# Forming the low parts of the second half's gated values on GpSimd instead of VectorE

## The chip, the cores and the metric

One core of a Trainium2 chip. The metric is the device time of one execution in microseconds (us), the median over runs. The program is one launch that takes its inputs from HBM and writes its output there.

## The reference

A block on x of shape 4 x 256 x 512 (1024 tokens): layer norm, then causal attention with 32 heads of 16 and one shared key and value head, and beside it a gated feed-forward layer with low-rank additions. Cut to what matters here:

```python
xn = layernorm(x)
s = softmax_causal((xn @ wq) @ (xn @ wk).T / 4) @ (xn @ wv) @ wo      # 32 heads, one k and v
h1 = xn @ w1.T + 2 * (xn @ A1.T) @ B1.T                               # hidden size 1376
h3 = xn @ w3.T + 2 * (xn @ A3.T) @ B3.T
g = silu(h1) * h3                                                     # the gated values
f = g @ w2.T + 2 * (g @ A2.T) @ B2.T
out = x + s * silu(f)
```

All is float32.

## The kernel before

**Split operands.** Matmuls run in a rounded float32 type. To keep accuracy, an operand is held as a high part (a rounded copy, made by ScalarE) and a low part (operand minus high part). A product is then three passes: high x high, high x low, low x high. So each weight tile and each tile of activations is followed by one subtraction of 128 x 512 that forms its low part. Weights get theirs on GpSimd (`split_low`, L1205 to L1210).

**Tiles.** The hidden size is padded to `HT` = 11 tiles of 128. The tokens are in two halves of 512. The gated values lie in `g` (128 x 11 x 1024). A `gsplit` step (half, k) stands for tile k of one half: ScalarE copies the high part into a ring of four entries (L968 to L976), which uses the buffer `w13`, then GpSimd or VectorE subtracts to form the low part, as `low_on_pool(half, k)` says (L75 to L77). VectorE does it at L1153 to L1159 and counts on semaphore `g_lo`; GpSimd does it at L1261 to L1267 and counts on `g_lo_pool`. ScalarE may write entry n once TensorE is through with entry n - 4.

**The order.** `plan()` (L85 to L189) writes out one list of steps by hand. Every engine walks through this list and executes what it has to do at each step, so the list fixes the program order of each engine; engines meet only in semaphores. The feed-forward steps are interleaved with the 16 attention units (exponentials, masks, sums, the turn of the output), whose masks of exponentials run on GpSimd (L1248 to L1260).

**The down projection.** `ffn2` (half, k, pair, crossed), L799 to L825, is one step of six matmuls (64 rows each); four such steps use one tile k. At L806 to L809 TensorE waits for the low part of the tile that the step reads. `gsplit` of tile k + 2 stands behind the first step of tile k, so it is listed two tiles, eight steps, ahead of its use.

**The end of the list.** When the attention units are through, `rest` (L180 to L185) is what is left of the down projection of the second half, from the middle of its tile 5. To three of its groups further work is added: two splits of `wo` (high part on ScalarE, low on GpSimd) and two `osplit` of the first half, again two and two, and then the four `osplit` of the second half. `osplit` splits the attention output: ScalarE L977 to L985, GpSimd L1268 to L1272. With the second half's tiles called (1, k), the list from (1, 7) on holds these splits in this order: (1, 7); wo 0, wo 1, osplit (0, 0), (0, 1); (1, 8); wo 2, wo 3, osplit (0, 2), (0, 3); (1, 9); osplit (1, 0) to (1, 3); (1, 10). The last eight steps of `ffn2` are reordered by L129 and L130: three of tile 9, the first of tile 10, the fourth of tile 9, then three of tile 10. The list goes on with the gates of the second half (`gate`, tanh on ScalarE, product on VectorE L1165), and the output projection `wo` (L827 to L837), whose result `fin` (VectorE, L1167 to L1183) multiplies and adds to x.

Of the kernel before, what the change touches and what calls it, by code (L numbers as in the profile page):

```python
# [19 lines left out]
HT = -(-HID // P)  # L20
# [29 lines left out]
PER_SLOT = 13  # L50

PV_IN = {16: 3}
LOW_ON_POOL = range(HT)

MERGE_IN = {0: (8, 7), 1: (9, 1), 2: (12, 1), 3: (12, 6), 4: (13, 7), 5: (14, 7)}
MAX_AT, MROW_AT, PV_AT, EXP_AT = (0, 3, 5), 11, 9, (9, 11, 12)
# [18 lines left out]
def low_on_pool(half, k):  # L75

    return half * HT + k in LOW_ON_POOL  # L77

# [1236 lines left out]
```

## Time and profile before

| | us |
|---|---|
| median of 3 runs | 317.18 (316.54 to 317.37) |
| profiled execution | 317.15 |
| its span in the profile | 315.4 |
| TensorE busy | 307.6 (98%) |
| VectorE busy | 214.3 (68%) |
| GpSimd busy | 134.7 (43%) |
| ScalarE busy | 124.7 (40%) |

Engines are named as in the profile: PE is TensorE's matmuls, PEld its weight loads, DVE VectorE, ACT ScalarE, POOL GpSimd. A row of a timeline has the start in us from the span's start, the duration in us, engine, line, operation, output and inputs, shape and count; a count over 1 means that instructions which follow one another on an engine are put together. In brackets stands how long the engine was idle before and what ended that. Instructions of one engine overlap by some hundredths of a us, and matmuls by more, as they are pipelined; the ends of matmuls are modelled. `w` is the program's name of the buffer that holds the ring of gated values, `stack` holds the parts of `wo` at the end, `qsplit`, `kst`, `ust` and `wq_s` those of the attention output.

### The profile page before, as it was taken

What the parts mean: (1) busy time and instruction counts of PE and PEld (TensorE: products, weight loads), DVE (VectorE), ACT (ScalarE), POOL (GpSimd) and SP (SyncE); (2) the same over time, 40 slices, a digit from 0 to 9 for tenths busy, and PEclk for the clock granted to TensorE, in tenths of its full rate; (3) what the DMA queues carried; (4) which work ended last, traced back from release to release, by engine and by line L of the source; (5) the groups of instructions that cost most, each with busy time, mean ns of one, the idle gap of its engine ahead of it and who ended that gap; (6) DMA issues with size and microseconds to landing.
All of it is one profiled execution on the core that took longest, in us unless ns stands there. A gap on an engine that the chain in (4) does not pass through costs nothing.

```text
span 315.4 us, 6969 instructions
## 1 busy us (share of the span) xinstructions
PE 307.6 (98%) x2583; PEld 242.6 (77%) x2583; DVE 214.3 (68%) x766; ACT 124.7 (40%) x203; POOL 134.7 (43%) x132
## 2 busy tenths in 40 slices
PE   8999899999999999999999999999899999999996
PEld 4877688979777786878788688878678768687885
DVE  7995857745696968387796828798685673462544
ACT  3555434225325351624415162636526265642000
POOL 2633751406124182565214134648687212794000
PEclk9999999999999999999999999999999999999999
DMA  7958292202610622093072107313622000220122
GB/s 254 359 188 129 62 182 78 68 0 57 112 37 23 120 54 67 15 185 109 2 118 53 36 3 120 94 59 78 129 70 67 4 4 0 69 66 2 67 102 101
DMA packets 15561, 26.33 MB, mean 83 GB/s; under 512 B 2292, under 2 KB 3412, under 8 KB 15528
## 3 DMA queue, kind: packets, MB, share of 16 engines
q1 hardware_dynamic: 15528, 25.89, 33.9%
q8 instruction: 21, 0.34, 0.5%
q14 instruction: 12, 0.10, 0.1%
HBM read 16.63 MB, written 2.10 MB: 59 GB/s over the span
## 4 chain that ended last, share of the span: by engine, by line
PE 91%; DVE 4%; DMA 2%; SPq 1%; issue 1%; ACT 1%; DVEq 0%
PE bank L713 37%; PE bank L822 19%; PE bank_pair L790 5%; PE bank_pair L601 4%; PE bank_pair L602 4%; PE bank_pair L603 4%; PE bank_pair L777 3%; PE bank_pair L741 2%; PE bank_pair L774 2%; PE bank_pair L794 2%; PE bank_pair L748 2%; PE bank L722 2%; PE bank_pair L634 1%; DMA ust<-g 1%; SPq L520 1%
## 5 line engine op out<-in xcount | busy, mean ns | idle before, releaser
L713 PE MATMUL bank<-xsplit,w 64*128 64x512 f32 x1056 | 139.2, 392 | 0.0
L713 PEld LDWEIGHTS bank<-xsplit,w 64*128 64x128 f32 x1056 | 103.1, 185 | 13.4 <-issue 1.1
L1122 DVE CUSTOM_DVE_ANT_0 bank_pair<-bank_pair,mask 128x256 f32<-128x256 f32 (+1 forms) x256 | 82.8, 391 | 28.9 <-PE bank_pair L741 27.6
L1257 POOL TENSOR_SCALAR_AFFINE_SELECT p<-p 128x512 f32<-128x512 f32 (+1 forms) x48 | 37.9, 793 | 102.9 <-ACT p L966 102.7
L966 ACT ACTIVATE p<-bank_pair 128x1024 f32<-128x1024 f32 x48 | 48.3, 1025 | 58.7 <-PE bank_pair L774 57.4
L822 PE MATMUL bank<-w,xsplit 64*128 64x512 f32 x336 | 41.9, 390 | 0.3 <-PE bank L822 0.3
L1209 POOL TENSOR_TENSOR w<-raw,w 128x512 fp32r<-128x512 f32 x22 | 28.3, 1293 | 21.6 <-ACT w L876 21.3
L822 PEld LDWEIGHTS bank<-w,xsplit 64*128 64x128 f32 x336 | 32.2, 185 | 6.8 <-issue 1.5
L1122 DVE DVE_READ_ACCUMULATOR2_ANT rowmax<- 128x1 f32 x256 | 35.8, 140 | 0.0
L948 ACT ACTIVATE g<-bank 128x512 f32<-128x512 f32 x22 | 13.2, 598 | 49.8 <-PE bank L722 49.8
L1103 DVE SCALAR_TENSOR_TENSOR g<-g,bank 128x512 f32<-128x512 f32 x22 | 15.1, 685 | 15.2 <-ACT g L948 15.2
L822 PE MATMUL bank<-w,wq_s 64*128 64x512 f32 x192 | 24.7, 391 | 0.0
L822 PEld LDWEIGHTS bank<-w,wq_s 64*128 64x128 f32 x192 | 18.2, 185 | 3.4 <-DVE g L1165 0.4
L1145 DVE STREAM_TRANSPOSE turned<-bank_pair 128x512 f32<-128x512 f32 x16 | 11.4, 712 | 9.8 <-PE bank_pair L794 9.7
L790 PE MATMUL bank_pair<-p,vext 128*32 128x512 f32 x128 | 17.0, 605 | 0.0
L976 ACT CAST w<-g 128x512 fp32r<-128x512 f32 x22 | 13.4, 617 | 7.3 <-PE bank L822 7.1
L1158 DVE TENSOR_TENSOR w<-g,w 128x512 fp32r<-128x512 f32 x11 | 11.1, 1027 | 6.8 <-ACT w L976 6.7
L1106 DVE SCALAR_TENSOR_TENSOR g<-g,bank 128x512 f32<-128x512 f32 x22 | 15.1, 687 | 0.8
L1266 POOL TENSOR_TENSOR w<-g,w 128x512 fp32r<-128x512 f32 x11 | 14.1, 1289 | 2.9 <-ACT w L976 2.9
L741 PEld LDWEIGHTS bank_pair<-kst,stack 48*128 48x128 f32 x128 | 13.0, 185 | 2.6 <-issue 0.9
L777 PE MATMUL bank_pair<-stack,kst 50*128 50x512 f32 x64 | 14.4, 439 | 0.0
L741 PE MATMUL bank_pair<-kst,stack 48*128 48x256 f32 x128 | 13.5, 281 | 0.5 <-DMA stack<-qsplit 0.5
(122 smaller groups left out, 415.4 us busy)
## 6 DMA issues: line engine op xcount, KB each, us to landing
stack<-qsplit SPq DMA_DIRECT2D x48, 128.0 KB, 4.5
raw<-in_w13T SPq DMA_DIRECT2D x22, 256.0 KB, 4.7
raw<-in_w2T SPq DMA_DIRECT2D x11, 256.0 KB, 2.8
g<-in_x SPq DMA_DIRECT2D x8, 256.0 KB, 4.3
raw<-in_xT SPq DMA_DIRECT2D x8, 256.0 KB, 2.8
outT<-p SPq DMA_DIRECT2D x7, 256.0 KB, 2.0
raw<-in_wq SPq DMA_DIRECT2D x4, 256.0 KB, 4.6
stack<-mrow SPq DMA_DIRECT2D x64, 4.0 KB
```

What stands on the lines that cost most here:

```text
L713: mm = pe.matmul(bank[2 * half + w][:, :], w13[rows, t % 2, w, w_part, c * P:(c + 1) * P], x_parts(c, half)[m_part][rows], start=not strai ...
L741: mm = pe.matmul(aux(step, e)[:, n * SEQ:(n + 1) * SEQ], st[rows, 2 * k + n, b2 * SEQ + P:b2 * SEQ + 2 * P], kst[rows, kcol:kcol + SEQ], s ...
L777: mm = pe.matmul(aux(step, e), kst[rows, kcol:kcol + P], st[rows, 2 * k - 2:2 * k, b2 * SEQ:(b2 + 1) * SEQ], start=True, stop=True)
L790: pe.matmul(ps[32 * j:32 * j + 32, :], vext[:, kt, :], p0[:, j // 2, :, j % 2, :], start=True, stop=False)
L822: mm = pe.matmul(bank[d][:, :], w[w_part][rows, d * P:(d + 1) * P], m[m_part][rows], start=(k, crossed, w_part, m_part) == (0, False, 0, 0 ...
L966: nc.scalar.activation(out, aux_both(step)[:, :, :], ACT.Exp, scale=SCORE_SCALE).then_inc(exp_done, 1)
L1103: link(nc.vector.scalar_tensor_tensor(out=g_src(half, t), in0=g_src(half, t), scalar=1.0, in1=bank[2 * half][:, :], op0=ALU.add, op1=ALU.m ...
L1106: nc.vector.scalar_tensor_tensor(out=g_src(half, t), in0=g_src(half, t), scalar=0.5, in1=bank[2 * half + 1][:, :], op0=ALU.mult, op1=ALU.m ...
L1122: last = nc.vector.tensor_tensor_reduce(out=scores, in0=scores, in1=m, scale=1.0, scalar=-3.0e38, op0=ALU.add, op1=ALU.max, accum_out=out)
L1209: nc.gpsimd.tensor_tensor(split_dst(entry, 1), split_src(entry), split_dst(entry, 0).bitcast(F32), ALU.subtract).then_inc(w_lo, 1)
L1257: nc.gpsimd.affine_select(out=v, in_=v, compare_op=ALU.is_ge, fill=0.0, base=0, pattern=[[0, nh], [1, P]], channel_multiplier=-1).then_inc ...
L1266: nc.gpsimd.tensor_tensor(g_entry(half, k, 1), g_src(half, k), g_entry(half, k, 0).bitcast(F32), ALU.subtract).then_inc(g_lo_pool, 1)
```

## The change

The set of `gsplit` entries whose low part is formed on GpSimd grows from the first 11 (the first half of the tokens) to all 22. VectorE then forms none. The list of steps, ScalarE's copies, the buffers and TensorE's matmuls are the same; for the second half TensorE waits on `g_lo_pool` in place of `g_lo`.

```diff
 PV_IN = {16: 3}
-LOW_ON_POOL = range(HT)
+LOW_ON_POOL = range(2 * HT)
```

## Rows read from the trace of the kernel before

**Rows 1.** Page, part 1: busy us, share of span, instructions.

```profile
PE 307.6 (98%) x2583; PEld 242.6 (77%) x2583; DVE 214.3 (68%) x766; ACT 124.7 (40%) x203; POOL 134.7 (43%) x132
```

**Rows 2.** Page, part 4: chain that ended last, by engine.

```profile
PE 91%; DVE 4%; DMA 2%; SPq 1%; issue 1%; ACT 1%; DVEq 0%
```

**Rows 3.** Waits of TensorE, whole run, then its weight loads from 240: total, times, longest.

```profile
PE bank_pair L842 <- DVE oT L1029: 1.5, 1, 1.5
...
PE bank_pair L774 <- DVE raw L1086: 0.8, 1, 0.8
...
PEld bank L822 <- DVE g L1165: 0.4, 1, 0.4
```

**Rows 4.** Timeline of TensorE from 240: start, duration, line, tiles, count.

```profile
255.59 1.06 PE L790 MATMUL bank_pair<-p,vext 128*32 128x512 f32 x8
...
272.36 16.66 PE L822 MATMUL bank<-w,xsplit 64*128 64x512 f32 x144
289.17 0.96 PE L822 MATMUL bank<-w,xsplit 64*128 64x512 f32 x6 [0.15 <-PE bank L822]
290.07 0.50 PE L601 MATMUL bank_pair<-kst,stack 128*128 128x512 f32 x1
```

**Rows 5.** Instructions of L1158 and L1266: count, ns min/median/max, first and last start.

```profile
L1158 DVE TENSOR_TENSOR w<-g,w x11: 650/707/1782, 247.6 to 279.6; 128x512 fp32r<-128x512 f32 x11
...
L1266 POOL TENSOR_TENSOR w<-g,w x11: 1277/1291/1300, 203.3 to 244.4; 128x512 fp32r<-128x512 f32 x11
```

**Rows 6.** Timeline of GpSimd from 190.

```profile
252.70 0.64 POOL L1257 TENSOR_SCALAR_AFFINE_SELECT p<-p 128x512 f32<-128x512 f32 x1 [0.62 <-ACT p L966]
254.13 0.64 POOL L1257 TENSOR_SCALAR_AFFINE_SELECT p<-p 128x512 f32<-128x512 f32 x1 [0.80 <-ACT p L966]
...
264.38 0.64 POOL L1257 TENSOR_SCALAR_AFFINE_SELECT p<-p 128x512 f32<-128x512 f32 x1 [0.52 <-ACT p L966]
...
270.28 2.53 POOL L1209 TENSOR_TENSOR stack<-raw,stack 128x512 fp32r<-128x512 f32 x2 [3.83 <-ACT stack L876]
272.76 2.75 POOL L1271 TENSOR_TENSOR qsplit<-oT,kst 128x512 fp32r<-128x512 f32 x2
...
278.88 3.44 POOL L1271 TENSOR_TENSOR qsplit<-oT,ust 128x512 fp32r<-128x512 f32 x2
282.28 5.04 POOL L1271 TENSOR_TENSOR wq_s<-oT,wq_s 128x512 fp32r<-128x512 f32 x4
```

**Rows 7.** Timeline of ScalarE from 235.

```profile
252.52 0.61 ACT L976 CAST w<-g 128x512 fp32r<-128x512 f32 x1
...
264.21 0.61 ACT L976 CAST w<-g 128x512 fp32r<-128x512 f32 x1
...
265.64 1.33 ACT L976 CAST w<-g 128x512 fp32r<-128x512 f32 x2
269.06 0.62 ACT L976 CAST w<-g 128x512 fp32r<-128x512 f32 x1 [2.10 <-PE bank L822]
...
278.91 0.62 ACT L976 CAST w<-g 128x512 fp32r<-128x512 f32 x1
```

**Rows 8.** Timeline of VectorE from 240.

```profile
273.54 0.81 DVE L1149 TENSOR_TENSOR on<-turned,rden 128x256 f32<-128x256 f32 x1
...
274.75 6.42 DVE L1158 TENSOR_TENSOR w<-g,w 128x512 fp32r<-128x512 f32 x4
```

**Rows 9.** Chain of waits in order of time, around 224: start, duration, what.

```profile
224.07 0.09 issue
224.16 0.50 PE bank_pair L774 x2
```

**Rows 10.** Timeline of TensorE at the start, line L842.

```profile
1.52 5.60 PE L842 MATMUL bank_pair<-oT 128*128 128x512 f32 x8 [1.52 <-DVE oT L1029]
...
8.03 1.03 PE L842 MATMUL bank_pair<-oT 128*128 128x256 f32 x4
```

**Rows 11.** Stretches: busy by engine, then PEclk (granted clock), DMA share, GB/s.

```profile
285.00:290.00 5.00, 4.84 (x42) 3.54 (x38) 0.99 (x2) 1.09 (x2) 2.32 (x2) 1.00 0.01 3
```

## The prediction

> **What bounds the kernel now.** I read four views, in this order. First the busy shares of the page: TensorE has work in 98% of the span, VectorE in 68% and GpSimd in 43% [rows 1]. Then the chain that ended last: 91% of it is TensorE [rows 2], so the reader should look for nothing but what makes TensorE wait. Third the waits: TensorE waits little. After the start, where it waits 1.5 us for the first memset, its longest wait for another engine is 0.8 us, and in the last 75 us one weight load waits 0.4 us for a gate of VectorE [rows 3]. No matmul waits for a low part of a gated value, on either engine. Fourth the timelines of the last 65 us, where all the moved work lies. TensorE's down projection of the second half ends in one unbroken run: 144 matmuls, 24 steps of six, from 272.36, then one more step at 289.17, then the output projection at 290.07 [rows 4]. The run lasts 16.66 us by that row, the pipelined end of the last matmul included (0.05), so one step is 16.61 / 24 = 0.692 us.
>
> So TensorE is the bound, and an edit off TensorE costs nothing until it makes a step of this run wait. The question is whether a low part comes later than the step that reads it.
>
> **What is removed.** VectorE loses 11 subtractions of 128x512, with a median of 0.71 us and up to 1.78 [rows 5]. None is on the chain of waits, so by itself this gives 0. Where could relief show? The only VectorE wait of TensorE in the last 75 us is the 0.4 us for a gate (L1165) [rows 3], and that gate had started behind ScalarE's tanh, not behind a low part. I cost the relief at 0, with -0.4 as its bound below. The last four removed (6.42 us together from 274.75) ran beside GpSimd, and both engines were slow there: GpSimd took 3.44 for two subtractions, 1.72 each, where four without company took 5.04, and VectorE 1.6 each [rows 6, 8]. That mutual slowing goes away.
>
> **What is added.** GpSimd gets the 11 subtractions, with a median of 1.29 us each [rows 5]. Back to back they start every 1.25 us: (5.04 - 1.29) / 3 [rows 6]. The change adds no semaphore and no DMA; ScalarE's copies and TensorE's waits keep their places. What moves is the place in a queue: each low part now stands in GpSimd's program order, behind masks and weight splits.
>
> *The first seven, (1,0) to (1,6).* Here GpSimd is mostly idle. The tightest place is (1,1): it goes between the two last masks of unit 14, and these gate the matmuls at 255.59 [rows 4]. GpSimd's mask at 252.70 takes 0.64 and its successor can start 0.60 later, at 253.30; ScalarE's high part of (1,1) ends at 252.52 + 0.61 = 253.13 [rows 6, 7]. So (1,1) runs from 253.30 and the next instruction can start at 254.55. The last mask, whose exponential is there by 254.13, moves from 254.13 to 254.55 and ends at 255.19 [rows 6]. TensorE needs it at 255.59: cover 0.4 us, cost 0. If the cover fails, the price is up to the 0.4 us by which the mask moved. (1,0), (1,2) and (1,3) have several us. The next place is (1,4), (1,5), (1,6): GpSimd is free of unit 15's middle mask at 264.38 + 0.64 = 265.02, the high part of (1,4) is there at 264.21 + 0.61 = 264.82, those of (1,5) and (1,6) by 265.64 + 1.33 = 266.97 [rows 6, 7]. Three subtractions and the last mask take 3 x 1.25 + 0.60 = 4.35, to 269.37, which is 0.4 us before the next part begins; cost 0.
>
> *The last four and what stands between them.* By the list of steps GpSimd now runs, from (1,7): (1,7), two splits of wo, two of the attention output's first half, (1,8), two of wo, two of the first half, (1,9), four of the second half, (1,10). That is 16 subtractions of one size, where before it was 12, from 270.28 to 287.32 [rows 6]. All inputs but the first come early: ScalarE has the last high part at 278.91 [rows 7], and VectorE's last piece of the attention output stands ahead of its low parts at 274.75 [rows 8]. So the chain is GpSimd's alone:
> - it starts when ScalarE has (1,7): 269.06 + 0.62 = 269.68 [rows 7], and 0.09 later for the release. That figure is from another wait, the 0.09 us between VectorE's end and the matmul that it released [rows 9]: 269.77;
> - the sixteenth starts 15 x 1.25 = 18.75 later, at 288.52, and takes 1.29: 289.81;
> - one thing of VectorE still runs beside it, the L1149 multiply at 273.54, which took 0.81 there [rows 8]; its neighbours on GpSimd were lengthened by 0.03 and 0.22 (2.75 for two, 2.50 undisturbed) [rows 6], part of that by a low part that is now gone. I take 0.1, between 0 and 0.4: 289.91;
> - the release: 290.00.
>
> When does TensorE want it? In the order of steps the first use of (1,10) is the 21st of the 24: 272.36 + 20 x 0.692 = 286.20. So TensorE stands for 290.00 - 286.20 = 3.80 us. TensorE executes in order, so the three other steps of that run, the single step behind it and the whole output projection wait behind that one step; nothing lies behind it that could use the time.
>
> (1,9) is the eleventh: 269.77 + 10 x 1.25 + 1.29 + 0.1 + 0.09 = 283.75, and it is wanted at the 18th step, 284.12. Cover 0.4 us, so cost 0; were it late, the delay would be taken off the later stall, not added to it. (1,8) has 4 us. The splits of wo and of the attention output come at most about 2 us later than before, the last at 288.5, and the projection that reads the second half's comes some 11 us after the first matmul of the projection at 290.07; no cost. The DMA queue: SyncE waits for wo's low parts before it loads the residual tiles of the second half, which stand over 20 us ahead of their use; no cost. After the stall everything to the end runs on TensorE as before, so none of it is won back.
>
> A rule that speaks against the change: GpSimd takes 1.29 us where VectorE took 0.71 [rows 5], 1.8 times. The Trainium skill ("GPSIMD Engine Reference", section 3.1) says that elementwise work belongs on VectorE and has the two-input operation 1.96 times slower on GpSimd; by that ratio 16 would take an estimated 16 x 1.39 = 22.2 us instead of 20.0, and the time would be 323.1. The trace has the duration itself, so it decides.
>
> **Sum.** 0 (relief) + 0 (first seven) + 3.80 (the last one late), against the profiled execution's 317.15 us, of which 315.4 are the span: 317.15 + 3.8 = 320.95, or 321.0. That execution lies 0.03 below the median of the runs (317.18). Own range of this case: with starts every 1.24 and no disturbance 269.77 + 18.6 + 1.29 + 0.09 = 289.75, a stall of 3.55; with 0.4 of disturbance and the first cover lost by 0.4, a stall of 4.5. Three runs spread from 316.54 to 317.37. So 320.2 to 321.9.
>
> **The rivals.**
>
> *The clock falls in the stall.* A stall of 3.8 us is longer than any in the trace, where the longest wait for another engine after the start is 0.8 [rows 3] and the granted clock is 1.00, 2.4 GHz, also around the gap of the last stage [rows 11]. The one stretch that hints at a price is the start: the warm-up's 3584 columns (six instructions of 512, two of 256) took 5.60 us from 1.52, where 1024 columns of the same line took 1.03 from 8.03 [rows 10], so 3.6 would have done, and 2.0 us were lost. The page's clock line shows 9 tenths or more in every slice, the start too, so the row doesn't prove that it was the clock. If TensorE came back at 1.2 GHz for as long as that, the time is 321.0 + 2.0 = 323.0. The Trainium skill ("TensorE: Matmul & The Clock Gate", section on HAM oscillation) tells of kernels in which waits for data bring the halved clock back; no run here shows it. For it speaks the length of the stall, against it that no row shows a fall.
>
> *GpSimd stays as slow as in the last stage.* If each of the sixteen took the 1.72 us of [rows 6], the chain would end at 269.77 + 16 x 1.72 = 297.3, and the time would be 317.15 + 11.1 = 328.2. Against it: those rows lie beside VectorE's low parts, which are gone, and later subtractions of the same size are back at 1.25. A part of this (some 1 to 3 us) is more likely than all.
>
> *The other side: the last low part is in time.* It needs the sixteen to end by 286.1, hence a start every 1.00 us instead of 1.25; at 1.06 the stall would be 0.9 us and within the measurement. Then only the relief remains, 0 to -0.4: 316.75 to 317.15, not slower. Against it: no subtraction of this size in the trace took under 1.27 [rows 5]. The same time comes out if the order of the list is not the order that I read. That the change doesn't do what it says I rule out: the condition holds for all 22 entries.
>
> **How the numbers follow.** Forecast 321.0 with a chance of 0.74; the clock falls (about 323.0) 0.12; GpSimd slower or a cover lost by more (322 to 328) 0.06; in time or nearly (316.7 to 318) 0.08. The range takes the first case whole and most of the second: 320.2 to 323.4, which leaves out under 2 in 10. About 0.3%, 0.95 us, is what a measurement of this kernel can tell from no change. Faster by more than that has no mechanism with a price: 0.02. Within it: 0.06. Slower: 0.92.
>
> **What would show it.** In the profile after: no low part on VectorE, 22 on GpSimd; GpSimd unbroken from about 269.8 to 290 in subtractions of 1.29; among TensorE's waits a new one for GpSimd's low part, one time, 3.6 to 4.5 us, between 286 and 290; the run of 144 matmuls cut after its twentieth step; the output projection at about 293.9; granted clock 1.00 behind the stall. I am wrong if TensorE waits at 255.6 or 284.1 too, if steps behind the stall take more than 0.69 us, or if GpSimd's chain ends early enough that the wait is under 1 us.

## The result, and the profile after

The changed kernel takes 323.55 us, the median of 4 runs (322.48 to 324.91), against 316.86 (316.40 to 317.37) for the kernel before: a ratio of 1.020, interval 1.0165 to 1.0235. The forecast was 321.0 in a range up to 323.4; the direction is as forecast, the time 2.5 us longer than the likeliest case and 0.15 us above the range. The profiled execution took 322.48 us, span 320.7, which is 5.3 us more than the span before.

The page's part 1 of the changed kernel, against [rows 1], and its part 4, against [rows 2]:

```profile
PE 308.3 (96%) x2583; PEld 242.6 (76%) x2583; DVE 204.4 (64%) x755; ACT 124.7 (39%) x203; POOL 146.7 (46%) x143
```

```profile
PE 83%; POOL 6%; DVE 4%; DMA 2%; SPq 1%; ACT 1%; issue 1%; POOLq 0%; DVEq 0%; ACTq 0%
```

VectorE has lost 9.9 us of work and GpSimd has won 12.0. GpSimd is busy for only 46% of the span, yet it now has 6% of the chain that ended last, where it had none. In the part that the change touches, the waits of TensorE have one row that [rows 3] hasn't (another new one, 0.9 us at L613, lies at 7 us, far ahead of it):

```profile
PE bank L822 <- POOL w L1266: 3.7, 1, 3.7
...
PE bank_pair L774 <- DVE raw L1086: 0.9, 1, 0.9
```

One wait, 3.7 us, on L1266, the low part of a gated value. Its place is in the timeline of TensorE, against [rows 4] (start, duration, line, operation, count):

```profile
255.12 1.06 PE L790 MATMUL bank_pair<-p,vext 128*32 128x512 f32 x8
...
271.91 13.94 PE L822 MATMUL bank<-w,xsplit 64*128 64x512 f32 x120
289.53 4.24 PE L822 MATMUL bank<-w,xsplit 64*128 64x512 f32 x24 [3.68 <-POOL w L1266]
293.92 1.21 PE L822 MATMUL bank<-w,xsplit 64*128 64x512 f32 x6 [0.15 <-PE bank L822]
295.05 0.50 PE L601 MATMUL bank_pair<-kst,stack 128*128 128x512 f32 x1
```

The run that was 144 matmuls long is cut after 120, which are 20 steps of six. The next four steps start at 289.53, behind the wait. The matmuls that depend on the last mask of unit 14 (255.12) and the long run (271.91) start 0.47 and 0.45 earlier than in [rows 4], as everything in this stretch does, and the run is whole up to its twentieth step; so neither the masks nor (1,9) came late. GpSimd's timeline, against [rows 6]:

```profile
252.83 1.30 POOL L1266 TENSOR_TENSOR w<-g,w 128x512 fp32r<-128x512 f32 x1
254.08 0.64 POOL L1257 TENSOR_SCALAR_AFFINE_SELECT p<-p 128x512 f32<-128x512 f32 x1
...
269.31 1.30 POOL L1266 TENSOR_TENSOR w<-g,w 128x512 fp32r<-128x512 f32 x1 [0.39 <-ACT w L976]
270.57 2.53 POOL L1209 TENSOR_TENSOR stack<-raw,stack 128x512 fp32r<-128x512 f32 x2
273.06 2.74 POOL L1271 TENSOR_TENSOR qsplit<-oT,kst 128x512 fp32r<-128x512 f32 x2
275.76 1.30 POOL L1266 TENSOR_TENSOR w<-g,w 128x512 fp32r<-128x512 f32 x1
277.02 2.55 POOL L1209 TENSOR_TENSOR stack<-raw,stack 128x512 fp32r<-128x512 f32 x2
279.52 2.54 POOL L1271 TENSOR_TENSOR qsplit<-oT,ust 128x512 fp32r<-128x512 f32 x2
282.02 1.29 POOL L1266 TENSOR_TENSOR w<-g,w 128x512 fp32r<-128x512 f32 x1
283.28 4.98 POOL L1271 TENSOR_TENSOR wq_s<-oT,wq_s 128x512 fp32r<-128x512 f32 x4
288.21 1.26 POOL L1266 TENSOR_TENSOR w<-g,w 128x512 fp32r<-128x512 f32 x1
```

From (1,7) at 269.31 to the end of (1,10) at 288.21 + 1.26 = 289.47 GpSimd is never idle: sixteen subtractions in 20.16 us. The last thing to read is the clock in the stretches around the restart (busy us of PE, PEld, DVE, ACT and POOL, then the granted clock):

```profile
286.00:288.00 2.00, 0.00 (x0) 0.00 (x0) 0.00 (x0) 0.00 (x0) 2.00 (x2) 1.00 0.00 0
288.00:290.00 2.00, 0.47 (x4) 0.43 (x6) 0.00 (x0) 0.00 (x0) 1.47 (x2) 1.00 0.00 0
290.00:292.00 2.00, 2.00 (x18) 1.58 (x16) 0.00 (x0) 0.00 (x0) 0.00 (x0) 0.77 0.00 0
292.00:294.00 2.00, 1.85 (x12) 0.97 (x8) 0.85 (x2) 1.09 (x2) 0.00 (x0) 0.50 0.00 0
294.00:296.00 2.00, 2.00 (x10) 1.44 (x11) 0.65 (x2) 0.84 (x2) 0.00 (x0) 0.88 0.00 0
296.00:298.00 2.00, 2.00 (x11) 1.62 (x10) 1.08 (x2) 0.25 (x1) 0.00 (x0) 1.00 0.00 0
```

While TensorE stands, and for the first part of its new work, 1.00 is granted. Then the clock is at its lower level, 1.2 GHz (0.50 in the whole stretch from 292 to 294), and the stretch from 296 has 1.00 again.

The 5.3 us add up from four landmarks of the two executions (start of the long run, restart, first matmul of the output projection, end of the span). Up to the long run: 271.91 against 272.36, -0.45. From there to the 21st step: 289.53 - 271.91 = 17.62 against 286.20 - 272.36 = 13.84, +3.78. From the 21st step to the output projection: 295.05 - 289.53 = 5.52 against 290.07 - 286.20 = 3.87, +1.65. From there to the end: 320.7 - 295.05 = 25.65 against 315.4 - 290.07 = 25.33, +0.32. Sum: 5.30. This execution is the fastest of the four, and the medians are 6.7 us apart. The repeat of this kernel below was profiled in an execution near its median (323.26 us): there the same four parts are +0.19, +3.79, +1.79 and +0.33, 6.1 in all. So the wait and what follows it are nearly the same in both, and most of the 0.8 between the two lies ahead of the long run.

### The profile page after: what moved, and what is told of

It is laid out like the page before. It is cut to its first block, busy times and chain, and to the rows that moved or that the text cites. A ratio compares the mean times of both kernels' runs of the same rounds, so it can differ in the third digit from the quotient of the medians.

```text
span 320.7 us, 6969 instructions
## 1 busy us (share of the span) xinstructions
PE 308.3 (96%) x2583; PEld 242.6 (76%) x2583; DVE 204.4 (64%) x755; ACT 124.7 (39%) x203; POOL 146.7 (46%) x143
## 4 chain that ended last, share of the span: by engine, by line
PE 83%; POOL 6%; DVE 4%; DMA 2%; SPq 1%; ACT 1%; issue 1%; POOLq 0%; DVEq 0%; ACTq 0%
PE bank L713 37%; PE bank L822 13%; PE bank_pair L790 4%; PE bank_pair L601 4%; PE bank_pair L603 4%; PE bank_pair L602 4%; PE bank_pair L777 3%; PE bank_pair L741 2%; PE bank_pair L774 2%; POOL w L1266 2%; PE bank_pair L748 2%; PE bank_pair L794 2%; PE bank L722 2%; POOL stack L1209 2%; POOL wq_s L1271 2%; PE bank_pair L634 1%
## 5 line engine op out<-in xcount | busy, mean ns | idle before, releaser
L822 PE MATMUL bank<-w,xsplit 64*128 64x512 f32 x336 | 43.7, 401 | 4.0 <-POOL w L1266 3.7
L822 PEld LDWEIGHTS bank<-w,xsplit 64*128 64x128 f32 x336 | 33.4, 190 | 11.1 <-POOL w L1266 4.6
L1122 DVE DVE_READ_ACCUMULATOR2_ANT rowmax<- 128x1 f32 x256 | 36.5, 142 | 0.0
L1266 POOL TENSOR_TENSOR w<-g,w 128x512 fp32r<-128x512 f32 x22 | 28.5, 1303 | 5.4 <-ACT w L976 5.4
L1103 DVE SCALAR_TENSOR_TENSOR g<-g,bank 128x512 f32<-128x512 f32 x22 | 15.1, 685 | 14.7 <-ACT g L948 14.6
L1165 DVE SCALAR_TENSOR_TENSOR g<-g,bank 128x512 f32<-128x512 f32 x8 | 5.1, 684 | 23.0 <-ACT g L992 23.0
L1106 DVE SCALAR_TENSOR_TENSOR g<-g,bank 128x512 f32<-128x512 f32 x22 | 15.1, 687 | 0.8
```

Of the source, the lines that this page charges most:

```text
L822: mm = pe.matmul(bank[d][:, :], w[w_part][rows, d * P:(d + 1) * P], m[m_part][rows], start=(k, crossed, w_part, m_part) == (0, False, 0, 0 ...
L1103: link(nc.vector.scalar_tensor_tensor(out=g_src(half, t), in0=g_src(half, t), scalar=1.0, in1=bank[2 * half][:, :], op0=ALU.add, op1=ALU.m ...
L1106: nc.vector.scalar_tensor_tensor(out=g_src(half, t), in0=g_src(half, t), scalar=0.5, in1=bank[2 * half + 1][:, :], op0=ALU.mult, op1=ALU.m ...
L1122: last = nc.vector.tensor_tensor_reduce(out=scores, in0=scores, in1=m, scale=1.0, scalar=-3.0e38, op0=ALU.add, op1=ALU.max, accum_out=out)
L1266: nc.gpsimd.tensor_tensor(g_entry(half, k, 1), g_src(half, k), g_entry(half, k, 0).bitcast(F32), ALU.subtract).then_inc(g_lo_pool, 1)
```

## The experiments

The theory: the whole loss comes from one low part, (1,10), which stands last in GpSimd's queue; it costs the wait itself, and on top of it the clock that falls behind the wait. The rivals: the slower subtraction costs something at each of the eleven places; the extra beyond the wait is not the clock. All kernels below were timed in two sets, each on one chip and beside the kernel before, which took 317.16 us in both sets.

**The changed kernel once more**, as the base of the others.

> The changed kernel again, beside the three others on the same chip: a wait of 3.7 us for (1,10) in each profile, a granted clock of 0.5 for some us behind it. Theory that both prices come in every execution: 322 to 325 us, no execution near 321. If the clock falls in some executions only: some near 321.

323.31 us (322.73 to 323.97), ratio 1.0195 (1.0171 to 1.0219); the profile has the same wait of 3.7 us, and the same fall:

```profile
288.00:290.00 2.00, 0.00 (x0) 0.00 (x0) 0.00 (x0) 0.00 (x0) 2.00 (x2) 1.00 0.00 0
290.00:292.00 2.00, 1.82 (x12) 1.44 (x14) 0.00 (x0) 0.00 (x0) 0.13 (x1) 0.72 0.00 0
292.00:294.00 2.00, 2.00 (x12) 1.58 (x10) 0.00 (x0) 0.14 (x1) 0.00 (x0) 0.50 0.00 0
```

In all nine executions of this kernel, four and five, the mean granted clock was 0.989 to 0.995, and none was near 321. The two profiled ones show the fall behind the wait; for the other seven the mean clock and the time speak for it. So both prices came in all nine.

**(1,10) ahead of the four last splits.** The list of steps gets the four `osplit` of the second half behind it:

```diff
-    rest[8] += [("osplit", 1, o) for o in range(4)]
+    rest[8] += [("osplit", 1, o) for o in range(0)]
+    rest[10] += [("osplit", 1, o) for o in range(0, 4)]
```

> The changed kernel with the four splits of the attention output's second half listed behind (1,10) instead of ahead of it; all 22 low parts stay on GpSimd. Theory (one low part late by its place in GpSimd's queue): (1,10) is now the twelfth subtraction of the chain and ends near 269.8 + 11 x 1.25 + 1.29 = 284.8, before TensorE wants it at 286.2; no wait for a low part, clock 1.00, 317 us, ratio 1.00 within 0.3%. Rival (GpSimd's slower subtraction costs for each of the eleven, or the masks come late): most of the loss stays, 320 us or more.

317.65 us, ratio 1.0019 (1.0004 to 1.0034). The run is whole again, and (1,10), the second of the pair at 284.29, ends at 286.83:

```profile
274.18 16.66 PE L823 MATMUL bank<-w,xsplit 64*128 64x512 f32 x144
```

```profile
281.76 2.56 POOL L1272 TENSOR_TENSOR qsplit<-oT,ust 128x512 fp32r<-128x512 f32 x2
284.29 2.54 POOL L1267 TENSOR_TENSOR w<-g,w 128x512 fp32r<-128x512 f32 x2
286.78 5.03 POOL L1272 TENSOR_TENSOR wq_s<-oT,wq_s 128x512 fp32r<-128x512 f32 x4
```

TensorE wants it at 274.18 + 20 x 0.692 = 288.02, so there are 1.2 us to spare. All 22 low parts are on GpSimd here, each as slow as in the changed kernel, and nearly all of the loss is gone: the rival of eleven small costs falls. What costs is the place in GpSimd's queue. The starts in these rows are 1.8 us later than in [rows 4] for a reason outside the change: the profiled execution is the slowest of the twelve (319.34; the others took 317.13 to 318.35). In it TensorE stood 1.50 us for a transfer until 33.90 (0.52 in the kernel before), and the granted clock was 0.58 from 34 to 36 and 0.56 from 36 to 38.

**Only (1,10) back on VectorE.**

```diff
-LOW_ON_POOL = range(2 * HT)
+LOW_ON_POOL = range(2 * HT - 1)
```

> The changed kernel with only (1,10) formed on VectorE, the other ten of the second half on GpSimd. Theory: VectorE has it near 279.8, no wait, 317 us, ratio 1.00 within 0.3%; relief of VectorE from ten subtractions gives 0 to -0.4 us. Rival (eleven small costs): ten elevenths of the loss stay, about 322 us.

317.95 us, ratio 1.0024 (1.0011 to 1.0036). One entry out of eleven carries the loss. VectorE is relieved of ten subtractions and nothing is won by that; both this kernel and the one above lie some 0.2% over the kernel before, which is a loss that I had not forecast. A part of it shows in the timelines of TensorE and GpSimd of this kernel, and the rest lies at the end (below):

```profile
272.90 17.01 PE L822 MATMUL bank<-w,xsplit 64*128 64x512 f32 x144
```

```profile
280.51 3.00 POOL L1271 TENSOR_TENSOR qsplit<-oT,ust 128x512 fp32r<-128x512 f32 x2
283.48 1.28 POOL L1266 TENSOR_TENSOR w<-g,w 128x512 fp32r<-128x512 f32 x1
```

VectorE's one subtraction (1.00 us from 280.10) overlaps GpSimd's pair at 280.51, which takes 3.00 in place of the 2.54 of the changed kernel. So (1,9) ends at 283.48 + 1.28 = 284.76, a little behind the 284.66 (272.90 + 17 x 0.692) at which its step is due, and the run takes 17.01 in place of 16.66.

**Only (1,10) on GpSimd**, from the other side:

```diff
-LOW_ON_POOL = range(HT)
+LOW_ON_POOL = [*range(HT), 2 * HT - 1]
```

> The kernel before with only (1,10) moved to GpSimd; the ten others of the second half stay on VectorE. The queue theory: (1,10) stands behind the twelve subtractions of before (they ended at 287.32, here some 0.4 earlier, as VectorE has one low part less beside them), so it ends near 288.1 and TensorE waits about 2.0 us: 319.2 us with a clock of 1.00, about 321 if the clock falls. Rival (many small costs of eleven moved subtractions): one eleventh of the loss, 317.7 us.

320.39 us (319.70 to 321.33), ratio 1.0099 (1.0067 to 1.0132); half of the whole loss with one subtraction moved out of eleven. The wait is 1.8 us, as the chain is shorter. The profiled execution has a clock of 1.00 behind it, but the six executions fall into two groups: three of 319.7 to 319.9 with a mean clock of 1.000, three of 320.9 to 321.3 with 0.995. So at this length the clock falls in some executions and in others not, 1.3 us apart.

**Spare matmuls in place of the idle.** TensorE works while it waits:

```diff
 def ffn2(step):
     ...
+    if (half, k, pair, crossed) == (1, HT - 1, 0, False):
+        pe.wait_ge(o_turned, UNITS)
+        pe.wait_ge(exp_done, 3 * UNITS)
+        for _ in range(FILL):
+            pe.matmul(bank_pair[1][:, 1], split_dst(("w2", k - 1), 0)[:, 0:P],
+                      g_entry(half, k - 1, 0), start=True, stop=True)
     if low_on_pool(half, k):
         pe.wait_ge(g_lo_pool, pool_no["gsplit", half, k] + 1)
```

With `FILL` = 15:

> The changed kernel with 15 spare matmuls of 128x128 by 512 columns (15 x 0.23 = 3.5 us, their result is not used) ahead of the step that waits for (1,10), so that TensorE works while the low part is late. Theory (the idle of 3.7 us is what makes the granted clock fall): the low part is as late as in the changed kernel, the idle is about 0.2 us, granted clock 1.00 behind it, 317 + 3.7 = 320.7 us, 1.5 to 4 us less than the changed kernel. Rival (the clock falls for another reason, or the extra over 3.7 us is not the clock): as the changed kernel, 322.5 to 325 us.

321.64 us (321.55 to 321.92), ratio 1.014 (1.0121 to 1.0159): 1.67 us less than the changed kernel beside it, though the low part comes as late. Timeline of TensorE and the stretches behind the restart:

```profile
272.40 13.94 PE L829 MATMUL bank<-w,xsplit 64*128 64x512 f32 x120
286.27 3.72 PE L811 MATMUL bank_pair<-w,xsplit 128*128 128x512 f32 x15
290.10 3.01 PE L829 MATMUL bank<-w,xsplit 64*128 64x512 f32 x24
293.27 0.96 PE L829 MATMUL bank<-w,xsplit 64*128 64x512 f32 x6 [0.15 <-PE bank L829]
```

```profile
290.00:292.00 2.00, 1.90 (x16) 1.60 (x18) 0.00 (x0) 0.00 (x0) 0.04 (x1) 1.00 0.00 0
292.00:294.00 2.00, 1.84 (x16) 1.11 (x14) 0.89 (x2) 1.09 (x2) 0.00 (x0) 1.00 0.00 0
```

The 24 matmuls behind the wait take 3.01 us here and 4.24 in the changed kernel, and the clock stays at 1.00. This separates the two prices: the lateness, and the idle TensorE that loses its clock. Against the 320.7 that I expected it is 0.9 long; in the profile the restart is 3.86 late by the long run's start (290.10 - 272.40 = 17.70 against 13.84), and the rest are the small terms below.

**Less idle.** The same with `FILL` = 7, so the same lateness with half of the idle:

> The changed kernel with 7 spare matmuls (1.6 us, their result is not used) ahead of the step that waits for (1,10): the low part is as late as in the changed kernel, but the idle of TensorE is about 2 us instead of 3.7. If it is the length of the idle that makes the clock fall and 2 us don't do: clock 1.00, about 321.3 us as with 15 spare matmuls. If 2 us do: 322.5 us or more.

322.15 us (321.57 to 323.65), ratio 1.0152 (1.0118 to 1.0185): between the two expectations. In the profiled execution the idle was 1.9 us and the clock fell:

```profile
290.00:292.00 2.00, 1.43 (x8) 1.19 (x10) 0.00 (x0) 0.00 (x0) 0.51 (x1) 0.74 0.00 0
292.00:294.00 2.00, 2.00 (x12) 1.50 (x12) 0.00 (x0) 0.00 (x0) 0.00 (x0) 0.50 0.00 0
```

Two of its six executions have a mean clock of 0.994, four of 0.999 or 1.000. So my reading that 2 us do or don't was too simple: at this length the clock falls in some executions and not in others.

**Shorter waits.** Three or two of the four splits ahead of (1,10), the others behind it:

```diff
-    rest[8] += [("osplit", 1, o) for o in range(4)]
+    rest[8] += [("osplit", 1, o) for o in range(3)]
+    rest[10] += [("osplit", 1, o) for o in range(3, 4)]
```

> The changed kernel with three of the four splits of the second half's attention output ahead of (1,10) and one behind it. The queue theory: (1,10) comes one subtraction earlier, so TensorE waits 3.7 - 1.25 = 2.45 us. If the clock falls with any stall of this kind: about 317.2 + 2.45 + 1.7 = 321.3 us. If only with a longer one: 319.6 us and a clock of 1.00.

> The changed kernel with two splits ahead of (1,10) and two behind it. The queue theory: a wait of 3.7 - 2.5 = 1.2 us. Clock falling with any stall: about 317.2 + 1.2 + 1.7 = 320.1 us; only with a longer one: 318.4 us and a clock of 1.00.

Three ahead: 321.46 us (320.46 to 321.82), ratio 1.0128 (1.0097 to 1.0158), and the clock low in four of six executions. Two ahead: 319.15 us (318.64 to 320.07), ratio 1.0061 (1.0039 to 1.0082), and the clock low in none of nine. The restart in each:

```profile
288.87 4.50 PE L823 MATMUL bank<-w,xsplit 64*128 64x512 f32 x24 [2.47 <-POOL w L1267]
```

```profile
287.22 3.01 PE L823 MATMUL bank<-w,xsplit 64*128 64x512 f32 x24 [1.25 <-POOL w L1267]
```

The wait goes 3.7, 2.5, 1.25 with one split less ahead each time, a step of 1.2 us, which is the pitch of GpSimd's subtractions. That is the queue theory in a row of three. The same 24 matmuls take 4.50 us with the low clock and 3.01 without.

## Why the prediction was right, and where it failed

- **Relief of VectorE, 0.** Right: no gain in the kernel with ten subtractions less on VectorE (ratio 1.0024), nor in the one with eleven less.
- **The first seven low parts, 0.** Right in the changed kernel's trace: (1,1) ran from 252.83, the last mask of unit 14 followed at 254.08, and TensorE's matmuls started in their place.
- **The chain of sixteen.** Forecast 20.14 us from the start of (1,7) to the end of (1,10), 269.77 to 289.91; measured 20.16. The rival in which GpSimd keeps the 1.72 us of the stage before is out: without VectorE's low parts it took 1.25 for each. The estimate of 22.2 us for the sixteen is out by the same rows; that its 323.1 lies near the measured time is chance. In the forecast's 20.14 two small misses cancel: the multiply of VectorE put the next subtraction back by 0.20 instead of 0.1, and the last five subtractions took 0.10 less.
- **The lateness.** Forecast 3.80, measured 3.78, of which 3.68 is the wait itself. (1,9) was in time, as forecast.
- **The step that failed: no price for the clock in the likeliest case.** I had the fall as a rival at 323.0 with a chance of 0.12, as no row of the trace before showed one. By the mean clock it came in nine executions of nine. It shows in the signs that I had named: the clock behind the stall was 0.50 and not 1.00, the four steps behind it took 4.24 us where four times 0.69 is 2.8, and the output projection began at 295.05 and not at 293.9. The row that I had was a wait of 0.8 us; it could not speak for one of 3.7, and the kernel with waits of 1.25 in which the clock stayed shows that short waits tell nothing of long ones. The Trainium skill's page "TensorE: Matmul & The Clock Gate" (section on HAM oscillation), which I had named beside that rival, says that waits for data bring the halved clock back; the traces agree (0.50 from 292 to 294), and the time by that rule, 323.0, is the nearer one. The price that I had given the rival was near: 2.0 from the slow start; measured 1.65 between restart and output projection (0.19 of it comes with any restart, below), and 1.67 between the medians with and without spare matmuls. That nearness is luck as far as the trace goes: in the kernel before the granted clock is 1.00 in each microsecond of that start, so the row isn't shown to be the same effect.
- **Small terms that I left out.** A restart without the fall also costs: with the clock at 1.00 the steps from the restart to the output projection took 4.06 us (290.10 to 294.16 with 15 spare matmuls, and the same with two splits ahead) against 3.87 unbroken, +0.19. And from the first matmul of the output projection to the end of the span it is 25.6 to 25.7 us in all the profiled kernels with all 22 low parts on GpSimd, 25.3 in the kernel before, in the one with (1,10) on VectorE and in the one with only (1,10) on GpSimd. The 0.3 us lie behind VectorE's last instruction. From its end (313.22 in the kernel before) to the end of the device time 3.93 us pass in the kernel before and 4.19 to 4.37 in all the changed ones; where the span isn't longer, the time outside it is (2.19 us with (1,10) on VectorE, 2.00 with only (1,10) on GpSimd, 1.75 before). So each of these kernels pays 0.26 to 0.44 us there, and the cause of that stays open. With (1,10) ahead it is 0.37 of the 0.49 between the medians. With (1,10) on VectorE it is 0.44, and with the 0.35 of the longer run that makes the 0.79 between the medians; but these parts come from one profiled execution each.

The kernel with (1,10) ahead is the best of the variants with all low parts on GpSimd, and the kernel before is still the faster one. Nothing in the runs points to a gain from unloading VectorE here, as VectorE is not what TensorE waits for.

## What to carry to other kernels

An engine that is 43% busy can still be the wrong place for one more instruction: what counts is its place in the queue behind which the bound engine waits, so walk the queue of the new engine from its last free moment to the instruction with the nearest deadline, as here 16 x 1.25 us against 16.4. If that instruction is late, look first whether it can be listed ahead of work with a later deadline; moving four splits behind it took nearly the whole loss away. And price a wait of TensorE as the wait plus the clock: here 3.7 us of idle cost 5.4 up to the output projection, and 1.25 us of idle cost no clock in nine executions.

## What the runs showed that I had not expected

- The clock did not fall during the idle. In the changed kernel 1.00 was granted through the whole wait, 285.8 to 289.5, and the fall came only when TensorE was at work again: in half-microsecond stretches 1.00 up to 291.0, and 0.56 in the one from there.

```profile
289.50:290.00 0.50, 0.47 (x4) 0.43 (x6) 0.00 (x0) 0.00 (x0) 0.00 (x0) 1.00 0.00 0
290.00:290.50 0.50, 0.50 (x8) 0.40 (x6) 0.00 (x0) 0.00 (x0) 0.00 (x0) 1.00 0.00 0
290.50:291.00 0.50, 0.50 (x8) 0.41 (x6) 0.00 (x0) 0.00 (x0) 0.00 (x0) 1.00 0.00 0
291.00:291.50 0.50, 0.50 (x6) 0.37 (x5) 0.00 (x0) 0.00 (x0) 0.00 (x0) 0.56 0.00 0
...
294.50:295.00 0.50, 0.50 (x6) 0.19 (x2) 0.00 (x0) 0.00 (x0) 0.00 (x0) 1.00 0.00 0
```

- For middle lengths of idle the clock falls in some executions and not in others. Executions with a mean clock of 0.995 or less: 9 of 9 at 3.7 us, 4 of 6 at 2.5, 3 of 6 and 2 of 6 at 1.8 and 1.9, none of 9 at 1.25. The count has some noise, as a mean doesn't tell where the clock was low: 3 of the 37 executions of the kernel before that ran beside them have such a mean clock too, and in the kernel with (1,10) ahead the one fall that a trace shows lay at 34 to 38, behind the wait of 1.50 us for a transfer. Nor do mean clock and time always go together: an execution of 321.80 with three splits ahead and one of 322.99 with 7 spare matmuls have a mean of 1.000.
- Beside GpSimd's subtractions a multiply of VectorE was slowed far more than they were. The multiply L1149 between two units took 0.42 us alone; [rows 8] had it at 0.81 beside one of GpSimd's, and here it took 1.55, while GpSimd's pair at 273.06 grew from 2.50 to 2.74:

```profile
258.10 0.42 DVE L1149 TENSOR_TENSOR on<-turned,rden 128x256 f32<-128x256 f32 x1
...
273.09 1.55 DVE L1149 TENSOR_TENSOR on<-turned,rden 128x256 f32<-128x256 f32 x1
```
